# Decay exponents left in PSUM, the causal mask added by a matmul, the row's own sum as the bias of the exponential

**Trace summary.** How to read it: one execution, slowest core, us unless ns; L and a number is a source line. 1 busy time by engine, 2 the same in 40 slices (tenths; PEclk the granted TensorE clock), 3 DMA queues, 4 the chain that set the end, 5 groups by cost and what they waited for, 6 DMA issues and landing times. The chain is left out here.

```text
span 4802.2 us, 48510 instructions
## 1 busy us (share of the span) xinstructions
PE 3294.5 (69%) x16200; PEld 2535.0 (53%) x16200; DVE 2505.1 (52%) x5930; ACT 1081.4 (23%) x1907; POOL 840.7 (18%) x692
## 2 busy tenths in 40 slices
PE   0388888656877868637999333323886269999998
PEld 0366666523433434426888322223775258888886
DVE  8366666675655656530110277761222566666665
ACT  0122222123322323102222011111221123333332
POOL 0011211001001000231000300004113323333333
PEclk9966655577988889758999655656998579999998
DMA  5100000024031130023444400025554110000001
GB/s 207 35 1 0 0 0 0 10 52 67 1 40 19 22 40 1 6 103 133 173 175 168 153 10 7 7 71 217 189 188 162 31 40 14 18 14 17 18 14 37
DMA packets 159168, 295.14 MB, mean 61 GB/s; under 512 B 59356, under 2 KB 114792, under 8 KB 145176
## 3 DMA queue, kind: packets, MB, share of 16 engines
q1 hardware_dynamic: 148248, 261.50, 17.7%
q0 software_dynamic: 10752, 31.47, 1.9%
HBM read 219.52 MB, written 73.40 MB: 61 GB/s over the span
## 5 line engine op out<-in xcount | busy, mean ns | idle before, releaser
L1566 PE MATMUL banks<-l_x_high,ms_w_high 128*128 128x512 f32 x816 | 328.0, 402 | 81.8 <-PEq L64 64.1
L1621 POOL TENSOR_TENSOR ms_hid_low<-ms_hid,ms_hid_cut 128x512 fp32r<-128x512 f32 x204 | 273.6, 1341 | 555.1 <-DVE ms_hid_cut L91 555.1
L941 PE MATMUL banks<-ah_probs,ah_v 128*64 128x256 f32 (+3 forms) x1280 | 368.1, 422 | 0.0
L996 DVE TENSOR_REDUCE ah_max<-banks 128x1 f32<-128x128 f32 (+5 forms) x384 | 231.4, 606 | 236.6 <-PE banks L906 234.5
L1662 DVE SCALAR_TENSOR_TENSOR h_res<-banks,ms_comb,h_res 128x256 f32<-128x256 f32 x816 | 336.4, 476 | 0.0
L1568 PE MATMUL banks<-l_x_low,ms_w_high 128*128 128x512 f32 x816 | 324.8, 398 | 0.0
L1567 PE MATMUL banks<-l_x_high,ms_w_low 128*128 128x512 f32 x816 | 324.3, 397 | 0.0
L978 ACT ACTIVATE ah_probs<-banks 128x512 f32<-128x512 f32 (+1 forms) x384 | 202.9, 543 | 526.6 <-PE banks L928 413.4
L1642 DVE TENSOR_TENSOR ms_hid<-ms_silu,banks 128x512 f32<-128x512 f32 x204 | 140.4, 688 | 303.7 <-ACT ms_silu L1603 273.9
L901 PE MATMUL banks<-ah_k,ah_q 96*128 96x512 bf16 (+3 forms) x384 | 142.1, 374 | 178.2 <-DMA ah_k<-scr_qk 102.5
L1913 PE MATMUL banks<-eg_xT,eg_w 128*128 128x256 f32 x1024 | 233.9, 388 | 6.8 <-DVE eg_xT L1946 3.5
(11 more groups left out here) (488 smaller groups left out, 6792.3 us busy)
## 6 DMA issues: line engine op xcount, KB each, us to landing
ec_w<-in_m_w SPq DMA_DIRECT2D x36, 1282.0 KB, 6.0
eg_w<-in_m_w SPq DMA_DIRECT2D x36, 1028.0 KB, 5.3
eg_w<-in_m_w SPq DMA_DIRECT2D x36, 1024.0 KB, 7.3
scr_slots<-ssm_zeros SPq DMA_DIRECT2D x5, 4096.0 KB
ec_x<-scr_slots SPq DMA_DIRECT2D x40, 512.0 KB, 6.5
ms_w<-in_m_w SPq DMA_DIRECT2D x42, 384.0 KB, 3.1
eg_x<-scr_slots SPq DMA_DIRECT2D x40, 256.0 KB, 7.0
scr_qk<-ap_parts SPq DMA_DIRECT2D x72, 128.0 KB, 2.3
```

The source lines that it names most:

```text
L941: mm = pe.matmul(ps[0:4 * E, bank, lo % 512:(hi - 1) % 512 + 1], vb[:, kb, h // 2, h % 2, :], probs[:, h % 2, at0 + lo:at0 + hi], start=(k ...
L996: dve.tensor_reduce(mx[:, i % 2, qc:qc + 1], src[:, 0:(qc + 1) * P], AX_X, ALU.max).then_inc(s_used, 1)
L1566: pe.matmul(out, ah, bh, start=first, stop=False)
L1621: pool.tensor_tensor(hl[:, n % 3, :], hid[:, n % 2, :], hm[:, n % 2, :], ALU.subtract).then_inc(low_ready, 1)
```

**Old kernel.**

| | before |
|---|---|
| time, median of 3 runs | 4805.42 us (4800.61 to 4806.84) |
| the profiled execution: its span | 4802.2 us |
| TensorE, weight loads, VectorE, ScalarE, GpSimd busy | 3294.5, 2535.0, 2505.1, 1081.4, 840.7 us |
| mean granted TensorE clock | 0.795 |

**Computes.**

```python
def step(carry, inp):                       # one token; L0_attn, 8 heads h, j = 2 decays per head
    S, z = carry
    q_t, k_t, v_t, beta_t, mix_t, g_t = inp
    beta_eff = jnp.minimum(jax.nn.sigmoid(beta_t) * r, 0.9999)
    outer = jnp.einsum('bhd,bhe->bhde', k_t, v_t).astype(jnp.float32)[:, :, None]
    S = S * beta_eff[..., None, None] + g_t[:, :, None, None, None] * outer
    z = z * beta_eff[..., None] + g_t[:, :, None, None] * k_t[:, :, None, :]
    num = jnp.einsum('bhd,bhjde->bhje', q_t, S)
    denom = jnp.einsum('bhd,bhjd->bhj', q_t, z) + EPS
    w = jax.nn.softmax(mix_t, axis=-1)[..., None]
    y_t = jnp.sum(num / denom[..., None] * w, axis=2)
    return ((S, z), y_t)
```

**Patch.** VectorE's subtraction and minimum go, and with them the buffer for the exponents. A matmul of the identity (bf16) with the mask, repeated four times (128x512, bf16), opens the accumulation in the PSUM bank, and the four matmuls that spread c[t] add to it. ScalarE reads PSUM and takes the exponential in four instructions per group, each with -c[s] of its decay as the bias; VectorE makes -c once per chunk. VectorE's order within the loop changes too: the combination of a finished batch comes first, then the read state's scaling, the product of group n in turn n (before, of group n-1), and then the masking of the update. The list of semaphores, left out here, loses e_used and gains ncc_ready.

```diff
--- before.py
+++ after.py
@@ -298,9 +298,11 @@
         wv = s.sb("dn_wv", [P, DC, D + 40])
         wout = s.sb("dn_wout", [P, DC, D])
         rows = s.sb("dn_rows", [P, 3 * D + 40 + 16])
-        masks = s.sb("dn_masks", [P, 3 * P + 2 * 4 * E1])
+        masks = s.sb("dn_masks", [P, 2 * P + 2 * 4 * E1])
         selc = s.sb("dn_sel", [48, 16, P], BF16)
         identb = s.sb("dn_identb", [P, P], BF16)
+        cmask4 = s.sb("dn_cmask4", [P, 4 * P], BF16)
+        ncc = s.sb("dn_ncum", [P, NB, 16])
         S = s.sb("dn_state", [P, NB, 2, 2 * 4 * E1])
         xn, xnb, hb = s.sb("dn_xn", [P, NB, D]), s.sb("dn_xnb", [P, NB, D]), s.sb("dn_hb", [P, NB, D])
         xnT = s.sb("dn_xnT", [P, DC, NB * P])
@@ -321,7 +323,7 @@
         ec, kd, dtot = s.sb("dn_ec", [P, NB, 16]), s.sb("dn_kd", [P, NB, 16]), s.sb("dn_dtot", [P, NB, 16])
         vg = s.sb("dn_vg", [P, NB, 8, E1])
         kdk = s.sb("dn_kdk", [P, NB, 2, 8, 32])
-        Eb, Db, Mb = (s.sb(f"dn_{n}", [P, 2, 4, P]) for n in ("expo", "decay", "masked"))
+        Db, Mb = (s.sb(f"dn_{n}", [P, 2, 4, P]) for n in ("decay", "masked"))
         zt, um = s.sb("dn_zt", [P, 2, 2, 8, E1]), s.sb("dn_um", [P, 2, 2 * 4 * E1])
         den = s.sb("dn_den", [P, 2, 16])
         yy = s.sb("dn_y2", [P, 2, 8, 32])
@@ -330,8 +332,8 @@
         stats, mv, rs, ltmp = s.sb("dn_stats", [P, NB, 6]), s.sb("dn_mv", [P, NB, 2]), s.sb("dn_rs", [P, NB]), s.sb("dn_ltmp", [P, 2, NB])
         bout, lng, lnb, gb, floor = (rows[:, 0:D], rows[:, D:2 * D], rows[:, 2 * D:3 * D],
                                      rows[:, 3 * D:3 * D + 40], rows[:, 3 * D + 40:3 * D + 56])
-        tri_le, ones, cmask = masks[:, 0:P], masks[:, P:2 * P], masks[:, 2 * P:3 * P]
-        bdmask = masks[:, 3 * P:3 * P + 2 * 4 * E1]
+        tri_le, ones = masks[:, 0:P], masks[:, P:2 * P]
+        bdmask = masks[:, 2 * P:2 * P + 2 * 4 * E1]
         kt_u = kt[:].rearrange("p b (f r e) -> p b (f r) e", f=2, r=4)
 
         def norm(dve, link, hc):
@@ -343,9 +345,10 @@
                 @block.sync
                 def _(sp):
                     for dst, n in ((wqk[:], "dn_wqk"), (wv[:], "dn_wv"), (wout[:], "dn_wout"), (rows[:], "dn_rows"),
-                                   (masks[:], "dn_masks"), (selc[:], "dn_sel"), (identb[:], "identb")):
+                                   (masks[:], "dn_masks"), (selc[:], "dn_sel"), (identb[:], "identb"),
+                                   (cmask4[:], "dn_cmask4")):
                         sp.dma_start(dst, g.d[n]).then_inc(loaded, 16)
-                    sp.wait_ge(loaded, 16 * 7)
+                    sp.wait_ge(loaded, 16 * 8)
 
                 @block.vector
                 def _(dve):
...
@@ -456,16 +459,17 @@
                                 mm.then_inc(z_psum, 1)
                             if n >= 2:
                                 pe.wait_ge(m_done, n - 1)
-                                pe.wait_ge(e_used, n - 1)
+                                pe.wait_ge(d_ready, n - 1)
                             hr = slice(32 * r, 32 * r + 32)
                             for f in range(2):
                                 pe.matmul(ps[:, 4 + n % 2, f * P:(f + 1) * P],
                                           kT[hr, f, bs], qT[hr, f, bs], start=True, stop=True)
+                            pe.matmul(ps[:, 6 + n % 2, :], identb[:], cmask4[:], start=True, stop=False)
                             for f in range(2):
                                 for j in range(2):
                                     k = 2 * f + j
                                     mm = pe.matmul(ps[:, 6 + n % 2, k * P:(k + 1) * P], selc[:, f * 8 + j * 4 + r, :],
-                                                   crows[:, bs], start=True, stop=True)
+                                                   crows[:, bs], start=False, stop=k == 3)
                             mm.then_inc(ae_psum, 1)
                             if r == 2:
                                 pe.wait_ge(z_used, b + 1)
@@ -522,11 +526,18 @@
                     act.activation(kd[:], cres[:, 1], ACT.Exp).then_inc(kd_ready, 1)
                     act.wait_ge(crows_psum, 1)
                     act.activation(crows[:], ps[0:48, 7, 0:NB * P // 2].bitcast(BF16), ACT.Copy).then_inc(crows_ready, 1)
+                    act.wait_ge(ncc_ready, 1)
                     for n in range(NB * NG):
-                        act.wait_ge(e_used, n + 1)
+                        b, r = divmod(n, NG)
+                        act.wait_ge(ae_psum, n + 1)
                         if n >= 2:
                             act.wait_ge(m_done, n - 1)
-                        act.activation(Db[:, n % 2], Eb[:, n % 2], ACT.Exp).then_inc(d_ready, 1)
+                        for f in range(2):
+                            for j in range(2):
+                                k, hj = 2 * f + j, 8 * f + 4 * j + r
+                                op = act.activation(Db[:, n % 2, k], ps[:, 6 + n % 2, k * P:(k + 1) * P], ACT.Exp,
+                                                    bias=ncc[:, b, hj:hj + 1])
+                        op.then_inc(d_ready, 1)
 
                 @block.gpsimd
                 def _(pool):
@@ -592,6 +603,7 @@
                     dve.wait_ge(c_ready, 1)
                     dve.tensor_tensor(cres[:, 1], cc[:, 1], cc[:, 0], ALU.subtract).then_inc(kd_arg, 1)
                     link(dve.tensor_copy(csp[:, :, 0], cc[:, 0]))
+                    dve.tensor_scalar(ncc[:], cc[:, 0], -1.0, None, ALU.mult).then_inc(ncc_ready, 1)
                     link(dve.tensor_tensor(cres[:, 0], cc[:, 0], csp[:, :, 0], ALU.subtract))
                     link(dve.tensor_copy(csp[:, :, 1], cres[:, 0]))
                     link(dve.tensor_tensor(cres[:, 0], cres[:, 0], csp[:, :, 1], ALU.subtract))
@@ -604,37 +616,6 @@
                     dve.wait_ge(xnb_ready, 1)
                     norm(dve, link, h_next)
                     for n in range(NB * NG + 3):
-                        if 1 <= n <= NB * NG:
-                            dve.wait_ge(d_ready, n)
-                            if n >= 3:
-                                dve.wait_ge(y_psum, n - 2)
-                            a = ps[:, 4 + (n - 1) % 2, 0:256].rearrange("p (f t) -> p f t", f=2)
-                            dve.tensor_tensor(Mb[:, (n - 1) % 2].rearrange("p (f j) t -> p f j t", f=2),
-                                              Db[:, (n - 1) % 2].rearrange("p (f j) t -> p f j t", f=2),
-                                              bc(a.unsqueeze(2), [P, 2, 2, P]), ALU.mult).then_inc(m_done, 1)
-                        if n < NB * NG:
-                            b, r = divmod(n, NG)
-                            dve.wait_ge(ae_psum, n + 1)
-                            if n >= 2:
-                                dve.wait_ge(d_ready, n - 1)
-                            for f in range(2):
-                                for j in range(2):
-                                    k, hj = 2 * f + j, 8 * f + 4 * j + r
-                                    op = dve.scalar_tensor_tensor(Eb[:, n % 2, k, :], ps[:, 6 + n % 2, k * P:(k + 1) * P],
-                                                                  cc[:, 0, b, hj:hj + 1], cmask, ALU.subtract, ALU.min)
-                            op.then_inc(e_used, 1)
-                            if r == 0:
-                                dve.wait_ge(z_psum, b + 1)
-                                dve.wait_ge(ec_ready, 1)
-                                dve.tensor_tensor(zt[:, b % 2], ps[:, 2:4, 0:8 * E1].rearrange("p f (k e) -> p f k e", e=E1),
-                                                  bc(ec[:, b].rearrange("p (f k) -> p f k", f=2).unsqueeze(3), [P, 2, 8, E1]),
-                                                  ALU.mult).then_inc(z_used, 1)
-                            if r == 3:
-                                dve.wait_ge(u_psum, b + 1)
-                                if b >= 1:
-                                    dve.wait_ge(s_ready, b)
-                                dve.tensor_tensor(um[:], ps[:, 2:4, 0:8 * E1],
-                                                  bc(bdmask.unsqueeze(1), [P, 2, 8 * E1]), ALU.mult).then_inc(um_ready, 1)
                         if n >= 3 and (n - 3) % NG == NG - 1:
                             b = (n - 3) // NG
                             dve.wait_ge(y_psum, n - 2)
@@ -654,6 +635,27 @@
                             link(op)
                             dve.tensor_tensor(y[:, b].rearrange("p (h e) -> p h e", e=32), yy[:, 0], yy[:, 1], ALU.add
                                               ).then_inc(comb_done, 1)
+                        if n < NB * NG:
+                            b, r = divmod(n, NG)
+                            if r == 0:
+                                dve.wait_ge(z_psum, b + 1)
+                                dve.wait_ge(ec_ready, 1)
+                                dve.tensor_tensor(zt[:, b % 2], ps[:, 2:4, 0:8 * E1].rearrange("p f (k e) -> p f k e", e=E1),
```

(22 more changed lines are left out.)

**Outcome.** Run time went up by 1.3%.

| | before | after |
|---|---|---|
| time, median of 4 runs | 4804.99 us (4800.61 to 4806.84) | 4863.24 us (4861.03 to 4869.67) |
| ratio, 95% interval | | 1.0127 (1.0113 to 1.0141) |
| the profiled execution: its span | 4802.2 us | 4867.7 us |
| VectorE, ScalarE, TensorE busy | 2505.1, 1081.4, 3294.5 us | 2399.9, 1129.8, 3343.9 us |
| mean granted TensorE clock | 0.795 | 0.793 |

What follows compares the result with a forecast made beforehand. The prediction took the recurrence to be bound by TensorE at the 1.2 GHz level. Its terms, 38 + 27 - 7 + 1 = +59 us, gave 4864 us, range 4835 to 4882.

Steps and rivals of the forecast that it cites:

- mask matmul, 84 paid in full: In the recurrence: one added 512-column matmul per group, 0.45 us each, 14 groups in each of 6 chunks, 38 us more.
- gap at 18 borders between batches: At 3 borders of 6 chunks: TensorE idles about 1.5 us before the next batch's state matmul, 27 us more.
- first exponents gone from a chunk's start: At a chunk's start: the first exponents no longer stand before the first masked product, 1.1 us x 6, 7 us less.
- negated sums before the loop: On the way to the loop: the negated sums add about 0.2 us x 6, 1 us more.
- TensorE sets the pace, so relieving VectorE frees little: In the recurrence: TensorE is busy 18.00 of 18 us, so work leaving VectorE frees little; additions to TensorE cost in full.
- The rival, that added columns lift the clock: In the loop: added columns lift the clock out of 0.50, shortening every matmul, to about 4700 us; faster given 0.07.

**Why the prediction was right.**

The forecast was 4864 us and slower; measured were 4863.24 us, against 4804.99. The main cause is TensorE work: the added 512-column mask matmul. Put alone into the kernel before, it made that 45.0 us slower. The second cause is the new order on VectorE; with only the update's masking moved back ahead of the product, 26.7 of the 58.3 us went (30.0 by the two medians directly).

| term | forecast, us | shown, us |
|---|---|---|
| mask matmul, 84 paid in full | 38 | 45 |
| gap at 18 borders between batches | 27 | 27 |
| first exponents gone from a chunk's start | -7 | -7 |
| negated sums before the loop | 1 | 1 |
| wait for the finished batch's addition gone | none | -4 |
| sum | 59 | 62 |

- **TensorE sets the pace, so relieving VectorE frees little.** This held. Inside a batch TensorE is busy 18.00 of 18.00 us before and after, while VectorE's work in a batch fell from 10.70 us (in 18.00 of a batch's 18.19) to 6.47 (in 21.62). ScalarE's part costs little: with the exponentials computed twice, another 109 us of work, the kernel took 4.7 us more.
- **A mask matmul was put at 0.45 us, a little below the four 128-column matmuls.** This term was too small: one takes 0.53 to 0.54 us from its start to the next line's, as long as those four, and 84 of them make 45 us (14 of the 16 groups in each of 6 chunks, since two are issued while TensorE waits for VectorE). The step that failed is the inference that one set of weights instead of four makes it cheaper. Issued twice in a row with the same weights, the pair took 0.97 us, 0.43 more than one alone: 0.40 from the first to the second, and 0.57 from the second to the spreading matmuls with their other weights. So some 0.1 us of a lone one's slot is paid once, at the change to the next line; what it is there, the runs do not show. The Trainium skill, "TensorE: Matmul & The Clock Gate", section "Back-to-back issue gap", gives about columns divided by 1.2 GHz at the lower clock, an estimate of 0.43 us for 512: what the second matmul added agrees, and the 0.54 us of one alone is above it.
- **At a border TensorE idles for the product and the masking.** The forecast was that the masking, now behind the masked product, holds up the next batch's state matmul by about 1.5 us. This held: the trace shows 1.47 us of idle TensorE ahead of such a state matmul, 3 times in each of 6 chunks, and 3.38 us in place of 1.90 from the start of the value matmuls to that of the state matmul, 18 x 1.48 = 27 us. With the masking moved back ahead of the product it is 1.72 us, so the kernel before had lost 0.18 us there too. The terms that are left then (45 - 7 + 1 - 4, less 18 x 0.18 = 3) make 32 us over the kernel before, and 31.6 were measured.
- **The start of a chunk gets shorter.** The first exponents of VectorE are gone there. This held: from VectorE's first instruction of the loop to the matmuls that wait for it, 2.56 us became 1.35, 6 times. The negated sums cost 0.1 us per chunk rather than 0.2 (from the first split of the sums on VectorE to its work on q it is 1.18 us, before 1.08).
- **Not foreseen:** combining the finished batch first took away a 0.20 us wait of the value matmuls, 3 times in each of 6 chunks, 4 us in all. It covers half of the 7 us by which the mask matmul was too cheap, so the agreement to 1 us is partly luck. By the traces a chunk takes 123.86 us, before 113.59: 6 x 10.27 = 62 us. That is the sum of the table, 4 us above the difference of the medians and inside its interval (54 to 68); which of the terms the 4 us belong to, the runs do not show.
- **The rival, that added columns lift the clock,** did not happen in the change: 0.50 in the loop before and after. With the mask matmul doubled the clock did rise to the high level for parts of five of the six chunks, and the kernel was only 16.2 us slower than with one where 36 was the price at the low level. So the clock can rise in this loop, and the forecast's argument against it, that the engine already works without a gap, did not exclude it.

Not tried is the change without its mask matmul: without a mask the exponentials of tokens later than the row's own could overflow, so the mask would need another place.

**What to carry to other kernels.**

Ask which engine is without a gap in the stretch itself. When work moves from an engine that is busy 10.70 of 18 us to one that is busy 18.00 of 18, what it takes on the second engine is added to the time, and what it took on the first is not gained: VectorE lost 105 us of work here, and the mask matmul alone cost 45. When a loop's order is changed, look for the instruction that another engine waits for next, and put it ahead of any that has to wait for that engine's newest work: here that one instruction was worth 27 to 30 us. Price an added matmul by its slot, from its start to the next line's start in the same stretch and clock, and not by the length that its row gives (0.61 us here, for a slot of 0.54).

**What was not expected of the hardware.**

A TensorE that is busy for 18.00 of 18.00 us stayed at the granted clock of 0.50, the 1.2 GHz level, through the whole loop of both kernels. The Trainium skill, "TensorE: Matmul & The Clock Gate", section "Part 1: The HAM clock gate (the "warmup" mystery)", says that sustained activity releases the throttle: this trace does not agree if activity means busy time as the profile counts it. With a second 512-column mask matmul in every group the high level was granted for part of the loop (0.66 over 11 us), although idle gaps were there as well (9.28 of these 11 us busy). What the chip counts was not separated by these runs.
